# A two-layer model with routed experts on one core: the experts' weights by a DMA per tile, and the hidden layer computed already turned

## The chip, the cores and the metric

The kernel runs on one core of a Trainium2 chip. The metric is the device time of one execution in microseconds (us), from the host's runs of the whole program; the median of three runs stands for the kernel. Beside it one execution was recorded by the hardware profiler. Engines are TensorE (PE, with its weight loads as PEld), VectorE (DVE), ScalarE (ACT), GpSimd (POOL) and SyncE (SP), which here only issues DMAs. The names with a q (SPq, PEq) are the queues that feed them.

## The reference

Input are 4 sequences of 512 token ids, so 2048 tokens, which are 16 tiles of 128 rows. D is 256 columns.

```python
h = embed(x)                              # table rows, rounded to three values
h = h + attn0(layernorm(h))               # 16 heads, causal, output normalised
h = h + ffn0(layernorm(h))                # 8 experts, the best 2 for each token
h = h + attn1(layernorm(h))               # 16 heads, relative position bias
h = h + ffn1(layernorm(h))                # three layers with weights of +1 and -1

def ffn0(x):                              # x: 2048 x 256
    probs = softmax(x @ gate_w.T + gate_b)        # 8 experts
    gate = the two largest probs of a row, else 0
    h = relu(einsum('nd,edh->neh', x, w1) + b1)   # w1: 8 x 256 x 1024
    y = einsum('neh,eho->neo', h, w2) + b2        # w2: 8 x 1024 x 256
    return einsum('ne,neo->no', gate, y)
```

## The kernel before

The program is a sequence of stages, with a border at which all engines meet: `Stage` frees its semaphores at its end, and `begin` increments new ones and waits for all engines. Each stage has one block with a program per engine, tied by semaphores; the order within an engine is as written. The stages that matter here, in order, are the last part of the first attention (`rows_out_stage`, named attn0_out), `route_stage` (route), `experts_stage` (experts) and `combine_stage` (combine). The core of the first attention lies before, the second attention and the layers of signs behind them.

attn0_out projects the attention's rows, normalises and adds them. Its SP program has nothing to do with this: it issues the list `prefetch` (L1170). `tower` fills that list with w1 and w2 of all eight experts, one DMA of 1 MB for each of the 16, and b1c, the 32 KB of biases in pieces of 4 bytes. w1_all and w2_all stay on the chip until experts ends.

route normalises the rows (DVE L273 statistics, L294 rows; POOL L287 the inverse deviation), writes them to x_rows in DRAM, turns them on PE (L1377), multiplies by the gate's matrix (L1388), and then works out on DVE which two experts each token has and where its row goes. SP issues the gate's matrix and bias first (L1338, L1339), and PE's first instruction (L1367) waits for both. The result are 39 tiles of 128 rows, each with one expert: `tile_expert` names it, `gather_row` and `scatter_row` the rows to fetch and to write.

experts takes the 39 tiles, 0 to 38, with two slots (t % 2) for most buffers. For each tile POOL gathers the rows of x (L1574). PE turns them (`turn_x`, L1605) and ACT copies them out of PSUM into x_t. PE computes the hidden layer in rows (`hidden`, L1613: x_t is stationary and 512 columns of w1 stream, four matmuls, each of which is two instructions in f32). DVE copies its two halves to SBUF (L1699), PE turns it back in eight transposes (`turn_h`, L1625), ACT applies bias and Relu (L1674), and PE multiplies by w2 (`output`, L1632: 8 matmuls of 256 columns, 16 instructions). DVE adds b2 (L1707), and POOL scatters the rows into y_rows (L1590). In one turn of its loop PE does this:

```python
hidden(t, 1 - s, expert(t))
turn_x(t + 1, s, u + 1)
output(t - 1, s, expert(t - 1))
turn_h(t, 1 - s)
```

`expert(t)` loads the number of the tile's expert into a register (L1599), and it selects the part of w1_all or w2_all.

Of the kernel before, what the change touches and what calls it, by code (L numbers as in the profile page):

```python
# [17 lines left out]
P = 128  # L18
# [4 lines left out]
DC = D // P  # L23
# [1509 lines left out]
def experts_stage(nc, name, ident, wts, b1c, b2, tile_expert, gather_row, scatter_row, x_rows, y_rows, weights_in,  # L1533
# [8 lines left out]
    HALF = 512  # L1542
    with st:
        x_in = st.sb("x_in", [P, 2, D], F32)
        x_t = st.sb("x_t", [P, 2, DC, P], F32)
        h = st.sb("h", [P, 2, HIDDEN], F32)
        h_t = st.sb("h_t", [P, 2, HC, P], F32)
        y = st.sb("y", [P, 2, D], F32)
        b2r = st.sb("b2r", [P, EXPERTS, D], F32)
        ps_x = st.ps("x", [P, DC, P])  # L1550
        ps_h = [st.ps(f"h{i}", [P, HALF]) for i in range(2)]
        ps_t = [st.ps(f"t{i}", [P, HC // 2, P]) for i in range(2)]
        ps_y = st.ps("y", [P, D])
# [4 lines left out]
        t_ps, t_ready = st.sem("t_ps"), st.sem("t_ready")  # L1558
        y_ps, y_ready = st.sem("y_ps"), st.sem("y_ready")
        y_stored = [st.zero_sem(f"y_stored{s}") for s in range(2)]  # L1560
        w1, w2 = wts

        st.begin()
        with nc.Block() as block:
            @block.sync
            def _(sp):
                sp.dma_start(b2r[:], bass.AP(tensor=b2.tensor, offset=b2.offset, ap=[[0, P], [D, EXPERTS], [1, D]])
                             ).then_inc(loaded, 16)

# [27 lines left out]
            def _(pe):  # L1597
                def expert(t):
                    return pe.value_load(tile_expert[0:1, bass.ds(t, 1)], min_val=0, max_val=EXPERTS - 1)  # L1599

                def turn_x(t, s, u):
                    pe.wait_ge(x_loaded[s], 16 * u + 16)
                    pe.wait_ge(x_ready, count(t))
                    for c in range(DC):
                        last = nc.tensor.transpose(ps_x[:, c, :], x_in[:, s, c * P:(c + 1) * P], ident[:])  # L1605
# [22 lines left out]
                def output(t, s, e):  # L1628
                    pe.wait_ge(t_ready, count(t + 1))
                    pe.wait_ge(y_ready, count(t))  # L1630
                    for m in range(HC):
                        last = nc.tensor.matmul(ps_y[:], h_t[:, s, m, :],  # L1632
                                                w2[:, bass.ds(e, 1), m, :].rearrange("p a n -> p (a n)"),
                                                start=m == 0, stop=m == HC - 1)
                    last.then_inc(y_ps, 1)

                pe.wait_ge(weights_in, weights_all)
                turn_x(0, 0, 0)
                hidden(0, 0, expert(0))
                turn_x(1, 1, 0)  # L1640
                turn_h(0, 0)

                with pe.Fori(0, (n_tiles - 2) // 2) as u:
# [6 lines left out]
                for t in range((n_tiles - 2) // 2 * 2 + 1, n_tiles):  # L1650
                    hidden(t, t % 2, expert(t))
                    if t + 1 < n_tiles:
                        turn_x(t + 1, (t + 1) % 2, (t + 1) // 2)
                    output(t - 1, (t - 1) % 2, expert(t - 1))
                    turn_h(t, t % 2)
                output(n_tiles - 1, (n_tiles - 1) % 2, expert(n_tiles - 1))

            @block.scalar
            def _(act):
                act.wait_ge(weights_in, weights_all)  # L1660

                def step(t, s):
                    act.wait_ge(x_ps, count(t + 1))
                    act.wait_ge(h_ps, count(2 * t))
                    nc.scalar.activation(x_t[:, s, :, :], ps_x[:], ACT.Copy).then_inc(x_ready, 1)  # L1665

                def relu(t, s, after_first=True):
                    e = act.value_load(tile_expert[0:1, bass.ds(t, 1)], min_val=0, max_val=EXPERTS - 1)
                    if after_first:
                        act.wait_ge(y_ps, count(t - 1))  # L1670
                    for m in range(HC):
                        if m % (HC // 2) == 0:
                            act.wait_ge(t_ps, count(2 * t + m // (HC // 2) + 1))
                        last = nc.scalar.activation(h_t[:, s, m, :], ps_t[m // (HC // 2)][:, m % (HC // 2), :],  # L1674
                                                    ACT.Relu, bias=b1c[:, bass.ds(e * HC + m, 1)])
                    last.then_inc(t_ready, 1)


                step(0, 0)
                step(1, 1)  # L1680
                relu(0, 0, False)
                with act.Fori(0, (n_tiles - 2) // 2) as u:
                    for s in range(2):
                        t = 2 * u + s + 1
                        step(t + 1, s)
                        relu(t, 1 - s)
                for t in range((n_tiles - 2) // 2 * 2 + 1, n_tiles):
                    if t + 1 < n_tiles:
                        step(t + 1, (t + 1) % 2)
# [3 lines left out]
            def _(dve):  # L1693
                dve.wait_ge(loaded, count(16))

                def rows_of_hidden(t, s):
                    for half in range(2):
                        dve.wait_ge(h_ps, count(2 * t + half + 1))
                        nc.vector.tensor_copy(h[:, s, half * HALF:(half + 1) * HALF], ps_h[half][:]  # L1699
                                              ).then_inc(h_ready, 1)  # L1700

                def rows_of_output(t, s, u, first=False):
                    e = dve.value_load(tile_expert[0:1, bass.ds(t, 1)], min_val=0, max_val=EXPERTS - 1)
                    dve.wait_ge(y_ps, count(t + 1))
                    if first is False:
                        dve.wait_ge(y_stored[s], 16 * u)
                    nc.vector.tensor_tensor(y[:, s, :], ps_y[:],  # L1707
# [3 lines left out]
                def step(u, first):  # L1711
                    for s in range(2):
                        t = 2 * u + s + 1
                        dve.wait_ge(t_ps, count(2 * t - 2))
                        rows_of_hidden(t, 1 - s)
                        rows_of_output(t - 1, s, u, first)

                rows_of_hidden(0, 0)
                step(0, True)
                with dve.Fori(1, (n_tiles - 1) // 2) as u:  # L1720
                    step(u, False)
                for t in range((n_tiles - 1) // 2 * 2 + 1, n_tiles):
                    dve.wait_ge(t_ps, count(2 * t - 2))
                    rows_of_hidden(t, t % 2)
# [232 lines left out]
def tower(nc, x, L0_tok_weight, L0_attn_Wq, L0_attn_bq, L0_attn_Wk, L0_attn_bk, L0_attn_Wv, L0_attn_bv,  # L1957
# [9 lines left out]
    with ExitStack() as forever:  # L1967
# [29 lines left out]
        with ExitStack() as ctx:  # L1997
            wts = [ctx.enter_context(nc.sbuf_tensor("w1_all", [P, EXPERTS, DC, HIDDEN], F32)),
# [54 lines left out]
```

## Time and profile before

| | |
|---|---|
| median of 3 runs | 1375.7 us (1375.25 to 1380.56) |
| profiled execution | 1377.16 us |
| its span, first to last instruction | 1375.4 us |
| mean granted TensorE clock | 0.922 of full speed |
| busy: PE, PEld, DVE, ACT, POOL | 1051.7, 696.5, 726.0, 612.1, 218.5 us |
| moved by DMA | 128.20 MB |

The time of the profiled execution is the span and what lies around it. Busy PE is a share of time with matmuls in flight, not of peak. A DMA share of 1 means that all 16 DMA engines of the core have work.

### The profile page before, as it was taken

The page shows a single profiled execution, that of the slowest core. Times are in us where ns is not written, and L with a number is a line of the kernel's source. Part 1 is how long each engine was busy: PE and PEld are TensorE (multiplying, and loading weights), DVE is VectorE, ACT ScalarE, POOL GpSimd, SP SyncE. Part 2 cuts the span into 40 slices and gives each one's busy share as a digit, 9 for nine tenths or more (in the row PEclk, how much of TensorE's full clock was granted, in tenths as well). Part 3 has the DMA queues.
Part 4 walks back from the last instruction along what each step waited for, and adds up shares of the span by engine and source line. Part 5 has one row for each costly group of instructions (what it writes and reads, how often), then busy time and mean ns, then how long its engine had stood idle before and what let it go on. Part 6 is the DMA issues. An engine that isn't in the chain of part 4 may idle for free. (4 is left out here: it accounts for less than half of the span.)

```text
span 1375.4 us, 23247 instructions
## 1 busy us (share of the span) xinstructions
PE 1051.7 (76%) x7542; PEld 696.5 (51%) x7543; DVE 726.0 (53%) x1984; ACT 612.1 (45%) x1153; POOL 218.5 (16%) x321
## 2 busy tenths in 40 slices
PE   0005658888705499999999708699999998699998
PEld 0004523333505276676677507467777776445554
DVE  2357557777364422222222158488888886634432
ACT  2444316666401023323333235399999997322221
POOL 5002005333320122222222101030000000100000
PEclk9999959999955699999999959799999999899999
DMA  9962955300591101100111047742121000100000
GB/s 352 427 275 94 275 134 145 88 25 2 180 315 57 46 31 33 35 31 31 38 31 31 23 149 229 198 137 62 34 67 28 2 2 22 34 0 16 15 15 16
DMA packets 71419, 128.20 MB, mean 93 GB/s; under 512 B 18460, under 2 KB 58980, under 8 KB 68004
## 3 DMA queue, kind: packets, MB, share of 16 engines
q1 hardware_dynamic: 66820, 114.76, 26.0%
q0 software_dynamic: 4512, 12.33, 2.8%
q8 instruction: 49, 0.80, 0.3%
q14 instruction: 38, 0.31, 0.1%
HBM read 92.40 MB, written 34.47 MB: 92 GB/s over the span
## 5 line engine op out<-in xcount | busy, mean ns | idle before, releaser
L1041 ACT ACTIVATE attn_core_prob<-attn_core_neg,attn_core_row_min 128x512 f32<-128x512 f32 x256 | 176.7, 721 | 27.8 <-DVE attn_core_row_min L1085 25.9
L1085 DVE CUSTOM_DVE_ANT_0 attn_core_neg<-attn_core_ps_s,neg_rel 128x512 f32<-128x512 f32 x256 | 168.7, 685 | 32.3 <-PE attn_core_ps_s L985 32.2
L994 PE MATMUL attn_core_ps_t<-ident,attn_core_prob 128*128 128x128 f32 x1024 | 162.6, 282 | 12.1 <-ACT attn_core_prob L1041 12.0
L994 PEld LDWEIGHTS attn_core_ps_t<-ident,attn_core_prob 128*128 128x128 f32 x1024 | 118.3, 142 | 58.6 <-ACT attn_core_prob L1041 44.7
L1674 ACT ACTIVATE experts_h_t<-experts_ps_t,b1c 128x128 f32<-128x128 f32 x312 | 84.9, 383 | 136.1 <-PE experts_ps_t L1625 136.1
L1613 PE MATMUL experts_ps_h<-w_all,experts_x_t 128*128 x312 | 142.6, 600 | 1.2 <-ACT experts_x_t L1665 0.6
L1632 PE MATMUL experts_ps_y<-w_all,experts_h_t 128*128 x624 | 141.2, 379 | 2.1 <-ACT experts_h_t L1674 2.1
L879 DVE CUSTOM_DVE_ANT_0 attn_core_junk<-attn_core_ps_s,neg_causal 128x384 bf16<-128x384 f32 (+3 forms) x256 | 113.7, 486 | 43.0 <-PE attn_core_ps_s L754 41.8
L1632 PEld LDWEIGHTS experts_ps_y<-w_all,experts_h_t 128*128 128x128 f32 x624 | 115.6, 190 | 16.9 <-issue 2.8
L1699 DVE COPY experts_h<-experts_ps_h 128x512 f32<-128x512 f32 x78 | 54.0, 692 | 129.9 <-PE experts_ps_h L1613 129.9
L835 ACT ACTIVATE attn_core_prob_t<-attn_core_ps_t 128x1024 f32<-128x1024 f32 (+1 forms) x96 | 83.9, 878 | 68.5 <-PE attn_core_ps_t L778 67.3
L985 PE MATMUL attn_core_ps_s<-attn_k,attn_q 96*128 96x512 bf16 x256 | 99.1, 388 | 2.7 <-PEq L82 2.3
L1832 PE MATMUL signs_ps_layer<-signs_ga_hi,signs_wb 128*128 128x512 f16 x256 | 97.0, 379 | 0.0
L1832 PE MATMUL signs_ps_layer<-signs_ga_lo,signs_wb 128*128 128x512 f16 x256 | 97.0, 379 | 0.0
L1094 DVE COPY attn_core_prob_t<-attn_core_ps_t 128x512 f32<-128x512 f32 x128 | 87.8, 686 | 0.9 <-PE attn_core_ps_t L994 0.9
L1613 PEld LDWEIGHTS experts_ps_h<-w_all,experts_x_t 128*128 128x128 f32 x312 | 57.0, 193 | 59.0 <-issue 59.0
L754 PE MATMUL attn_core_ps_s<-attn_k,attn_q 96*128 96x384 bf16 (+3 forms) x256 | 71.2, 326 | 15.7 <-DVE attn_core_mins L879 12.1
L1707 DVE TENSOR_TENSOR experts_y<-experts_ps_y,experts_b2r 128x256 f32<-128x256 f32 x39 | 16.6, 425 | 125.3 <-PE experts_ps_y L1632 125.3
L1049 ACT ACTIVATE attn_core_prob_t<-attn_core_ps_t 128x512 f32<-128x512 f32 x128 | 75.1, 587 | 1.3
L1590 POOL DMA_INDIRECT y_rows<-experts_y,scatter_row x39 | 38.5, 987 | 228.4 <-DVE experts_y L1707 228.4
L251 PE MATMUL embed_ps_pmean<-embed_total,embed_ones 128*128 128x1 f32 x2 | 0.6, 346 | 94.6 <-DVE embed_total L222 94.6
L731 POOL TENSOR_SCALAR_AFFINE_SELECT attn_core_prob_t<-attn_core_prob_t 128x256 f32<-128x256 f32 (+1 forms) x96 | 46.3, 483 | 164.8 <-ACT attn_core_prob_t L835 164.6
(240 smaller groups left out, 1691.7 us busy)
## 6 DMA issues: line engine op xcount, KB each, us to landing
embed_ring<-in_L_tok_weight SPq DMA_DIRECT2D x16, 2000.0 KB, 14.9
w_all<-in_L_ffn_w SPq DMA_DIRECT2D x16, 1024.0 KB, 13.1
qk_scratch<-attn_qk_parts SPq DMA_DIRECT2D x32, 384.0 KB, 4.6
attn_q<-qk_scratch SPq DMA_DIRECT2D x6, 1536.0 KB, 10.3
attn_k<-qk_scratch SPq DMA_DIRECT2D x6, 1536.0 KB, 15.8
qk_scratch<-attn_qk_parts SPq DMA_DIRECT2D x32, 256.0 KB, 4.5
qk_scratch<-attn_qk_parts SPq DMA_DIRECT2D x32, 128.0 KB, 5.3
combine_y<-y_rows SPq DMA_DIRECT2D x4, 1024.0 KB, 10.0
```

The source lines that it names most:

```text
L835: nc.scalar.activation(prob_t[:, step % RING, heads[0]:heads[-1] + 1, 0:width].rearrange("p (x y) t -> p x y t", x=2), ps_t[fill % 2][:, : ...
L879: nc.vector.tensor_tensor_reduce(junk[:, n % JUNK, 0:width], scores_of(step, j), neg_causal[:, SEQ - width:], 1.0, BIG, ALU.add, ALU.min, ...
L985: nc.tensor.matmul(ps_s[n % 2][:, 0:width[i]], q[b % 2][:, h, i * P:(i + 1) * P], k[b % 2][:, h, 0:width[i]], start=True, stop=True).then_ ...
L994: last = nc.tensor.transpose(ps_t[slot][:, kt * P:(kt + 1) * P], prob[:, slot, kt * P:(kt + 1) * P], ident[:])
L1041: nc.scalar.activation(prob[:, slot, 0:width[i]], neg[:, slot, 0:width[i]], ACT.Exp, bias=row_min[:, slot:slot + 1], scale=-1.0).then_inc( ...
L1049: nc.scalar.activation(prob_t[:, n // 4 % 2, n % 4, 0:width[i]], ps_t[slot][:, 0:width[i]], ACT.Copy).then_inc(act_copied, 1)
L1085: nc.vector.tensor_tensor_reduce(neg[:, slot, 0:width[i]], ps_s[n % 2][:, 0:width[i]], neg_bias[:, lo:lo + width[i]], 1.0, BIG, ALU.add, A ...
L1094: nc.vector.tensor_copy(prob_t[:, n // 4 % 2, n % 4, 0:width[i]], ps_t[slot][:, 0:width[i]]).then_inc(dve_copied, 1)
L1613: last = nc.tensor.matmul(ps_h[half][:], x_t[:, s, c, :], w1[:, bass.ds(e, 1), c, half * HALF:(half + 1) * HALF].rearrange("p a n -> p (a ...
L1632: last = nc.tensor.matmul(ps_y[:], h_t[:, s, m, :], w2[:, bass.ds(e, 1), m, :].rearrange("p a n -> p (a n)"), start=m == 0, stop=m == HC - 1)
L1674: last = nc.scalar.activation(h_t[:, s, m, :], ps_t[m // (HC // 2)][:, m % (HC // 2), :], ACT.Relu, bias=b1c[:, bass.ds(e * HC + m, 1)])
L1832: last = nc.tensor.matmul(ps[m % 4][:], w[:, k, m * P:(m + 1) * P], src[x][:, k, :], start=k == 0 and x == 0, stop=k == chunks - 1 and x == 1)
```

## The change

The weights of the experts are no longer loaded ahead of the stage: the list in `tower` keeps only b1c, and w1_all and w2_all are gone. In experts SP loads w1 and w2 of each tile's expert into one of two slots, w1_of and w2_of, by a DMA of 1 MB each, so 78 of them, also where two tiles in a row have the same expert. It reads the expert's number into a register (`value_load`). From tile 2 on, w1 of tile t waits until the hidden layer of tile t-2 is done, and w2 of tile t until the output of tile t-2 is done. PE waits for the weights of its tile in `hidden` and `output`.

The hidden layer is computed already turned: 128 columns of w1 are stationary and the 128 rows of x_t stream, 16 matmuls a tile (32 instructions). Its copy h and `turn_h` are gone, and ACT applies the Relu to the matmuls' result itself. The copy of x_t goes from ACT to DVE. ps_x, ps_h and ps_y have two slots each.

```diff
-        h = st.sb("h", [P, 2, HIDDEN], F32)
         h_t = st.sb("h_t", [P, 2, HC, P], F32)
+        w1_of = st.sb("w1_of", [P, 2, DC, HIDDEN], F32)
+        w2_of = st.sb("w2_of", [P, 2, HC, D], F32)
...
+        FIRST, LAST = 3, (n_tiles - 2) // 2 * 2 + 1
+        TURNS = (LAST - FIRST) // 2
...
+                def weights_of(t, s, free=True):
+                    e = sp.value_load(tile_expert[0:1, bass.ds(t, 1)], min_val=0, max_val=EXPERTS - 1)
+                    if not free:
+                        sp.wait_ge(h_ps, count(2 * t - 2))
+                    sp.dma_start(w1_of[:, s], w1[bass.ds(e, 1)].rearrange("a (c p) n -> p (a c) n", p=P)
+                                 ).then_inc(w1_in[s], 16)
+                    if not free:
+                        sp.wait_ge(y_ps, count(t - 1))
+                    sp.dma_start(w2_of[:, s], w2[bass.ds(e, 1)].rearrange("a (c p) n -> p (a c) n", p=P)
+                                 ).then_inc(w2_in[s], 16)
+
+                for t in range(FIRST):
+                    weights_of(t, t % 2, t < 2)
+                with sp.Fori(1, TURNS + 1) as u:
+                    for s in range(2):
+                        weights_of(2 * u + s + 1, 1 - s, False)
+                for t in range(LAST, n_tiles):
+                    weights_of(t, t % 2, False)
...
-                def hidden(t, s, e):
+                def hidden(t, s, u, first=False):
+                    pe.wait_ge(w1_in[s], 16 * u + 16)
                     pe.wait_ge(x_ready, count(t + 1))
-                    pe.wait_ge(h_ready, count(2 * t))
+                    if not first:
+                        pe.wait_ge(h_ready, count(t - 1))
                     for half in range(2):
-                        for c in range(DC):
-                            last = nc.tensor.matmul(
-                                ps_h[half][:], x_t[:, s, c, :],
-                                w1[:, bass.ds(e, 1), c, half * HALF:(half + 1) * HALF].rearrange("p a n -> p (a n)"),
-                                start=c == 0, stop=c == DC - 1)
+                        for m in range(PER_BANK):
+                            at = (half * PER_BANK + m) * P
+                            for c in range(DC):
+                                last = nc.tensor.matmul(
+                                    ps_h[s][half][:, m, :],
+                                    w1_of[:, s, c, at:at + P],
+                                    x_t[:, s, c, :], start=c == 0, stop=c == DC - 1)
                         last.then_inc(h_ps, 1)
...
-                def turn_h(t, s):
-                    pe.wait_ge(t_ready, count(t))
-                    for half in range(2):
-                        pe.wait_ge(h_ready, count(2 * t + half + 1))
-                        for m in range(HC // 2):
-                            at = (half * HC // 2 + m) * P
-                            last = nc.tensor.transpose(ps_t[half][:, m, :], h[:, s, at:at + P], ident[:])
-                        last.then_inc(t_ps, 1)
...
+                with pe.Fori(1, TURNS + 1) as u:
                     for s in range(2):
                         t = 2 * u + s + 1
-                        hidden(t, 1 - s, expert(t))
+                        hidden(t, 1 - s, u + s)
                         turn_x(t + 1, s, u + 1)
-                        output(t - 1, s, expert(t - 1))
-                        turn_h(t, 1 - s)
+                        output(t - 1, s, u)
...
-            loads = [(on_chip[:, e], w[e].rearrange("(c p) n -> p c n", p=P), weights_in)
-                     for e in range(EXPERTS) for on_chip, w in zip(wts, (L0_ffn_w1, L0_ffn_w2))]
+            loads = []
             b1c = ctx.enter_context(nc.sbuf_tensor("b1c", [P, EXPERTS * HC], F32))
             loads.append((b1c[:], L0_ffn_b1.rearrange("e (m p) -> p (e m)", p=P), weights_in))
```

## Rows read from the trace of the kernel before

**Rows 1.** The page: engines' busy time; DMA share in 40 slices of the span.
```profile
PE 1051.7 (76%) x7542; PEld 696.5 (51%) x7543; DVE 726.0 (53%) x1984; ACT 612.1 (45%) x1153; POOL 218.5 (16%) x321
...
DMA  9962955300591101100111047742121000100000
```

**Rows 2.** Windows: stretch, length, busy of each engine, granted clock, DMA share, GB/s.
```profile
365.00:400.00 35.00, 14.41 (x74) 12.17 (x72) 25.04 (x84) 2.17 (x4) 5.64 (x8) 0.77 1.06 376
392.60:401.00 8.40, 0.00 (x0) 0.00 (x0) 0.00 (x0) 0.00 (x0) 0.00 (x0) 0.50 1.07 370
...
424.00:431.00 7.00, 6.97 (x34) 6.87 (x32) 0.00 (x0) 1.09 (x2) 0.00 (x0) 0.50 0.00 0
484.00:779.00 295.00, 295.00 (x1257) 205.36 (x1255) 66.76 (x112) 94.37 (x332) 70.54 (x72) 1.00 0.10 32
787.40:789.40 2.00, 0.00 (x0) 0.00 (x0) 0.00 (x0) 0.00 (x0) 0.00 (x0) 1.00 0.19 66
789.40:791.00 1.60, 0.00 (x0) 0.00 (x0) 0.00 (x0) 0.00 (x0) 0.00 (x0) 0.71 0.00 0
```

**Rows 3.** Timeline of experts: start, duration, engine, line; one turn of PE, the end.
```profile
484.29 3.60 PE L1613 MATMUL experts_ps_h<-w_all,experts_x_t 128*128 x8
487.73 0.38 PE L1605 MATMUL experts_ps_x<-ident,experts_x_in 128*128 128x128 f32 x2
487.95 3.62 PE L1632 MATMUL experts_ps_y<-w_all,experts_h_t 128*128 x16
491.40 1.04 PE L1625 MATMUL experts_ps_t<-ident,experts_h 128*128 128x128 f32 x8
492.14 2.18 ACT L1674 ACTIVATE experts_h_t<-experts_ps_t,b1c 128x128 f32<-128x128 f32 x8 [3.51 <-PE experts_ps_t L1625]
...
771.69 3.60 PE L1613 MATMUL experts_ps_h<-w_all,experts_x_t 128*128 x8
...
781.69 3.72 PE L1632 MATMUL experts_ps_y<-w_all,experts_h_t 128*128 x16 [2.07 <-ACT experts_h_t L1674]
```

**Rows 4.** Timeline of the border between attn0_out and route, brackets: idle before, releaser.
```profile
390.88 1.66 DVE L1262 SCALAR_TENSOR_TENSOR resid<-attn_out_y,attn_out_rstd,resid 128x256 f32<-128x256 f32 x4
397.05 4.03 SPq L1170 DMA_DIRECT2D b1c<-in_L_ffn_b  x1
403.80 6.43 SPq L1338 DMA_DIRECT2D route_gw<-in_L_ffn_gate_w  x1
...
407.03 1.38 DVE L294 TENSOR_SCALAR rows<-resid,route_mv,route_rstd 128x256 f32<-128x256 f32 x4
...
409.91 1.35 DVE L294 TENSOR_SCALAR rows<-resid,route_mv,route_rstd 128x256 f32<-128x256 f32 x4
...
413.11 0.38 PE L1367 MATMUL route_ps_c<-ident,route_gw 8*128 8x8 f32 x2 [32.09 <-DMA route_gb<-in_L_ffn_gate_b]
```

**Rows 5.** Timeline of PE in route, and a group with its mean ns.
```profile
413.76 3.68 PE L1377 MATMUL route_ps_x<-ident,rows 128*128 128x128 f32 x16 [0.27 <-ACT route_gw_t L1414]
...
420.22 2.32 PE L1388 MATMUL route_ps_l<-route_gw_t,route_x_t 128*128 128x8 f32 x16
...
424.13 6.83 PE L1388 MATMUL route_ps_l<-route_gw_t,route_x_t 128*128 128x8 f32 x32
...
438.91 0.64 PE L1397 MATMUL route_ps_c<-route_both,route_ones 128*128 128x128 f32 x2
L1397 PE MATMUL route_ps_c<-route_both,route_ones 128*128 128x128 f32 x2 | 0.6, 421 | 0.0
```

**Rows 6.** A DMA issue (us to landing) and the timeline of combine's first DMAs.
```profile
experts_b2r<-in_L_ffn_b SPq DMA_DIRECT2D x1, 1024.0 KB, 4.7
...
796.64 2.62 SPq L1743 DMA_DIRECT2D combine_y<-y_rows  x4
...
802.16 1.71 ACT L1751 ACTIVATE combine_second<-combine_y,gates 128x256 f32<-128x256 f32 x4 [20.61 <-DMA combine_y<-y_rows]
```

**Rows 7.** Timeline of PE at the start of experts, first hidden layer.
```profile
468.48 5.74 PE L1613 MATMUL experts_ps_h<-w_all,experts_x_t 128*128 x8 [0.61 <-ACT experts_x_t L1665]
```

More of the change, by code:

```diff
@@ L1541, in experts_stage @@
     n_tiles = tile_expert.shape[1]
-    HALF = 512
+    PER_BANK = HC // 2
     with st:
@@ L1597, in _, with turn_x @@
             def _(pe):
-                def expert(t):
-                    return pe.value_load(tile_expert[0:1, bass.ds(t, 1)], min_val=0, max_val=EXPERTS - 1)
-                def turn_x(t, s, u):
+                def turn_x(t, s, u, first=False):
                     pe.wait_ge(x_loaded[s], 16 * u + 16)
-                    pe.wait_ge(x_ready, count(t))
+                    if not first:
+                        pe.wait_ge(x_ready, count(t - 1))
                     for c in range(DC):
-                        last = nc.tensor.transpose(ps_x[:, c, :], x_in[:, s, c * P:(c + 1) * P], ident[:])
+                        last = nc.tensor.transpose(ps_x[s][:, c, :], x_in[:, s, c * P:(c + 1) * P], ident[:])
@@ L1631, in output @@
+                        last.then_inc(h_ps, 1)
+                def output(t, s, u, first=False):
+                    pe.wait_ge(w2_in[s], 16 * u + 16)
+                    pe.wait_ge(h_ready, count(t + 1))
+                    if not first:
+                        pe.wait_ge(y_ready, count(t - 1))
                     for m in range(HC):
-                        last = nc.tensor.matmul(ps_y[:], h_t[:, s, m, :],
-                                                w2[:, bass.ds(e, 1), m, :].rearrange("p a n -> p (a n)"),
+                        last = nc.tensor.matmul(ps_y[s][:], h_t[:, s, m, :],
+                                                w2_of[:, s, m, :],
@@ L1634, in output @@
                                                 start=m == 0, stop=m == HC - 1)
                     last.then_inc(y_ps, 1)
[L1637 to L1643, printed above, removed]
+                turn_x(0, 0, 0, True)
+                turn_x(1, 1, 0, True)
+                hidden(0, 0, 0, True)
+                for t in range(1, FIRST):
+                    hidden(t, t % 2, t // 2, t < 2)
+                    turn_x(t + 1, (t + 1) % 2, (t + 1) // 2)
+                    output(t - 1, (t - 1) % 2, (t - 1) // 2, t < 3)
@@ L1652, in _ @@
+                for t in range(LAST, n_tiles):
+                    hidden(t, t % 2, t // 2)
                     if t + 1 < n_tiles:
                         turn_x(t + 1, (t + 1) % 2, (t + 1) // 2)
-                    output(t - 1, (t - 1) % 2, expert(t - 1))
-                    turn_h(t, t % 2)
-                output(n_tiles - 1, (n_tiles - 1) % 2, expert(n_tiles - 1))
+                    output(t - 1, (t - 1) % 2, (t - 1) // 2)
+                output(n_tiles - 1, (n_tiles - 1) % 2, (n_tiles - 1) // 2)
@@ L1694, in _, with x_from_psum @@
                 dve.wait_ge(loaded, count(16))
[L1696 to L1700, printed above, removed]
+                def x_from_psum(t, s, first=False):
+                    dve.wait_ge(x_ps, count(t + 1))
+                    if not first:
+                        dve.wait_ge(h_ps, count(2 * t - 2))
+                    nc.vector.tensor_copy(x_t[:, s, :, :], ps_x[s][:]).then_inc(x_ready, 1)
                 def rows_of_output(t, s, u, first=False):
@@ L2006, in tower @@
                         scatter_row, x_rows)
-            experts_stage(nc, "experts", ident, wts, b1c, L0_ffn_b2, tile_expert, gather_row, scatter_row,
+            experts_stage(nc, "experts", ident, L0_ffn_w1, L0_ffn_w2, b1c, L0_ffn_b2, tile_expert, gather_row, scatter_row,
                           x_rows, y_rows, weights_in, 16 * len(loads))
```

77 lines of the change are left out of this document (30 added, 47 removed).

## The prediction, made before the changed kernel had run

> **What bounds the kernel now.** I read the page first [rows 1]: TensorE (PE) is busy for 76% of the span, and the DMA engines are full only in short stretches. The change touches one of them, experts, and two quiet stretches ahead of it, so I went on by stages: windows for clock and DMA, then the timeline at the borders.
>
> Inside experts PE alone sets the pace. From 484 to 779 us it is busy for 295.0 of 295.0 us at granted clock 1.00, while the DMA share is 0.10 [rows 2]. One tile is hidden 3.44, turn_x 0.22 and output 3.45 us, start to start, and the period is (771.69 - 484.29) / 36 = 7.98 us, which leaves 0.87 for turn_h [rows 3].
>
> Ahead of it the prefetch bounds. The last arithmetic of attn0_out ends at 392.54 us; SP then still issues prefetches until 401.08, and the next stage starts at 403.8 [rows 4]. [...] Then the gate's matrix, behind the prefetch in the same queue, takes 6.43 us to be issued, and PE starts route at 413.11, though the first normalised rows were there at 408.41 [rows 4].
>
> **Border of attn0_out and route: -8.6 us.** With 16 DMAs of 1 MB gone, only b1c is left. Its 4.03 us of issue [rows 4] start near 360 and lie beside PE and VectorE (DVE) work until 392.5. From the end of SP's work to route's first instruction are 403.80 - 401.08 = 2.7 us; I keep them and let the end of DVE's work take SP's place: 392.54 + 2.7 = 395.2. The bounds are -8.0 and -9.2 (another border gap of half a microsecond).
>
> **Inside route: -2.8 us.** Now the gate's matrix is there early, and the rows decide: those of the first sequence end 4.6 us after the stage's start (408.41 - 403.80), those of the second 7.5 [rows 4]. Before, PE started its turns at +10.0 and ran without a gap to 430.96, +27.2 [rows 5]. After, the first turn runs at +4.6 and the second at +7.5. From there 15.4 us are left (17.2 less the first turn's 1.8), if the granted clock is raised as early as before: +22.9. If it stays at its lower level (1.2 GHz), I count turns at 1.7 us (8 x 213 ns) and four sets of logits at 3.5 us (half of 6.83 [rows 5]): 7.5 + 3 x 1.7 + 4 x 3.5 = +26.6. The gain lies between 0.6 and 4.3; I take 2.8 as near the middle. The chain of DVE that follows is as before.
>
> **Hidden layer and turn_h.** Removed: 4 matmuls of 512 columns and 8 transposes a tile, two copies of 692 ns on DVE. Added: 16 matmuls of 128 columns with weights as the stationary operand, each two instructions. Streaming is the same 32 x 128 = 8 x 512 columns, 3.44 us. What can be dearer is loading 32 stationary tiles in place of 8. The route rows price it: 32 such loads beside matmuls of only 8 columns take 6.83 us at clock 0.50, 213 ns each [rows 2, 5], so 107 ns at full clock. A matmul of 128 f32 columns after another (L1397) starts 0.22 us after it at the low clock (0.64 us for two, less 421 ns for one) [rows 5], 110 ns at full clock, so the load lies beside the streaming. That gives 32 x 0.110 = 3.5 us. Upper bound: 16 loads in 2.32 us at a clock partly lowered, 0.145 us, or 4.6 us for the layer. Lower: 3.41. PE's work per tile becomes p = 3.5 + 0.22 + 3.45 + 0.05 for its waits = 7.25 us (bounds 7.1 and 8.4).
>
> ScalarE (ACT) keeps 8 Relus, 2.18 us [rows 3], and gives its copy of x_t to DVE; DVE has two instructions of 0.4 us a tile. Neither is near 7 us, and both finish a tile before PE needs them. PE's register loads of the expert vanish; they cost nothing, since PE had no gap.
>
> **Weights by DMA.** At the end of output(t-2), call it E, SP may issue w2(t) and then w1(t+1) (hidden(t-1) is done by then). w1(t+1) is the last of this burst and is needed first. Its landing after E, D, is: fixed 1.9 us (b2r's 1.05 MB took 4.7 from issue [rows 6], less 1.05/0.376), 2.10 MB at 376 GB/s [rows 2] = 5.6, and for the gather and scatter of a tile, share 0.10 [rows 2] of 7.98 = 0.8, about 0.7 of which meets the burst: D = 8.2 us. SP's value_load and second issue lie beside w2's 2.8 us. If the queues meet less, D = 7.5; by combine, whose first 1.05 MB came at 802.16, 5.5 us after its issue at 796.64 [rows 6], the fixed part is 2.7 and D = 9.1.
>
> Hidden(t+1) starts at the later of E + D and the end of output(t-1), and the next E is p after the start of hidden(t). So the gap between starts alternates p and D, the mean period is (p + D) / 2 = (7.25 + 8.2) / 2 = 7.73 us, and PE idles 0.95 us in every second tile. 36 x (7.73 - 7.98) = **-9.0 us**, between 36 x (7.25 - 7.98) = -26 and 36 x (8.4 - 7.98) = +15. The gathers on the other queue have two tiles of time; w2 lands 5 us after E and is needed after more than 7.
>
> **Start and end of the stage.** b2r, w1(0), w2(0), w1(1), w2(1) now queue from 462.1, 2.8 us each, with gathers between: w1(0) at some 470.5, hidden(0) at half clock until 476 (it took 5.74 us before, 3.60 at full clock [rows 3, 7]), w1(1) at 476, hidden(1) and output(0) until 483.5, where hidden(2) can start; before it was 484.29 [rows 3]: **-0.8** (bounds -3 and +2; w1(2), issued after hidden(0), lands near 482). At the end, from the start of hidden(38): before 781.69 + 3.72 - 771.69 = 13.7 us, with turn_h and a wait of 2.07 for the Relus [rows 3]; now 3.5 + 3.45 + 3.7 = 10.65, as the Relus lie under output(37): **-3.1**.
>
> **Sum.** -8.6 - 2.8 - 9.0 - 0.8 - 3.1 = -24.3 us. The profiled execution took 1377.16 us (span 1375.4 plus 1.8 around it), so 1352.9; the median of the runs, 1375.7, lies 1.5 lower: **1351.4 us**.
>
> **Rivals.**
> (a) *The transfers hide fully*: D at most 7.25. For it: 10% DMA share before, and bursts with breaks between them. Against: 2.10 MB alone take 5.6 us and b2r's fixed part is 1.9, together 7.5. Period 7.25: 17.3 us less, **1334 us**. The Trainium skill, "DMA: Bandwidth & Descriptors", section on the anatomy of one DMA, fits a DMA as 2.0 us plus bytes over 436 GB/s; an estimate by it is 6.8 us for the burst and so this rival. The trace agrees on the fixed part (1.9) and not on the rate (376).
> (b) *Loads of stationary tiles show*: 0.145 us a pair, p = 8.4, the transfers then hidden. For it: each matmul of 128 columns is no longer than its load. Against: the pair in L1397. Period 8.4: +15.1 in place of -9.0, **1375.5 us**, no change.
> (c) *The transfers are slower, and the kernel too*: the gathers move 32 GB/s at share 0.10 [rows 2], some 308 GB/s at a full share; with that rate and combine's fixed part, D = 2.7 + 6.8 + 0.8 = 10.3, period 8.8, **1389 us**. The loss begins where the period is 7.98 + 15.3/36 = 8.41, D = 9.6; by 0.5% from D = 9.9. Against: the 376 GB/s are for the very same rows of w1 and w2.
> (d) *The clock falls in the waits*. The first hidden layer, at partly low clock, took 5.74 us against 3.60 [rows 3, 7]; 18 such waits would cost 18 x 2.1 = 38 us: **1389 us**. Against: after the last output PE is idle from 785.4 and the clock is still 1.00 in 787.4 to 789.4, and 0.71 only after that [rows 2]; the waits here last 1 us. The Trainium skill, "TensorE: Matmul & The Clock Gate", section on HAM oscillation, tells of a kernel with few columns that lost its clock in every wait for a DMA; no run here shows that yet.
> (e) *The border does not move*, because something else held it: 11.4 us less gain, **1363 us**.
>
> **How the numbers follow.** A change under 0.5% (6.9 us) can't be told from none. Forecast 0.55, its own range 1340 to 1367 (D from 7.6 to 9.1); (a) 0.15, (b) 0.12, (c) 0.10, (d) 0.04, (e) 0.04. Faster: 0.55 + 0.15 + 0.04 = 0.74; (b) is same, 0.12; (c) and (d) slower, 0.14. The range of 1332 to 1378 takes in (a), (b) and (e), and leaves out (c) and (d).
>
> **What would show it.** Route starts near 395 and PE's first matmul there no longer waits for the gate; hidden's 32 matmuls span 3.5 us; starts of hidden alternate gaps of about 7.25 and 8.2 us, each long one ended by a DMA into w1_of; DMA share in the stage some 0.8; clock 1.00. A wait for w2_of, a stretch of hidden over 4 us, or landings of the bursts above 9.6 us would make the forecast wrong.

## The result: 1.1% slower, where 1.8% faster was forecast

The changed kernel took 1392.7 us (median of 4 runs, 1387.96 to 1397.69), the kernel before beside it 1376.4 (4 runs). The ratio is 1.0113, with a 95% interval of 1.0072 to 1.0155. Its profiled execution took 1397.69 us, 20.5 more than that of before, with a span of 1395.9; it is the slowest of the four, and the medians differ by 16.3 us. The forecast was 1351.4, range 1332 to 1378: wrong in sign and outside its range.

The page of the changed kernel, its busy times and its DMA share by slices, stands against [rows 1].

```profile
PE 1043.0 (75%) x8166; PEld 757.7 (54%) x8166; DVE 688.3 (49%) x1945; ACT 600.6 (43%) x1114; POOL 218.4 (16%) x321
...
DMA  9963855300110877788887644761212000100000
```

PE has 8.7 us less to do, and yet the kernel is 20 us longer: PE waits. The DMA peak ahead of route (slices 11 and 12, a 5 and a 9 before) is gone, and experts shows 0.7 to 0.8 in its place.

The timeline of the border and of PE in route answers to [rows 4, 5] (start, duration, engine, line; in brackets the idle time before and who ended it).

```profile
391.06 1.67 DVE L1262 SCALAR_TENSOR_TENSOR resid<-attn_out_y,attn_out_rstd,resid 128x256 f32<-128x256 f32 x4
395.31 0.30 SPq L1338 DMA_DIRECT2D route_gw<-in_L_ffn_gate_w  x1
...
400.06 1.94 PE L1377 MATMUL route_ps_x<-ident,rows 128*128 128x128 f32 x8 [1.50 <-DVE rows L294]
...
414.61 6.83 PE L1388 MATMUL route_ps_l<-route_gw_t,route_x_t 128*128 128x8 f32 x32
```

Route starts at 395.31, 8.5 us earlier, and PE begins its turns with the first rows. The last logits end at 421.44, 26.1 after the stage's start (27.2 before): PE stayed at the low clock.

The timeline of PE in experts answers to [rows 3, 7].

```profile
460.84 0.69 PE L1623 MATMUL experts_ps_x<-ident,experts_x_in 128*128 128x128 f32 x2 [11.59 <-DMA experts_x_in<-x_rows,gather_row]
463.58 0.69 PE L1623 MATMUL experts_ps_x<-ident,experts_x_in 128*128 128x128 f32 x2 [2.05 <-DMA experts_x_in<-x_rows,gather_row]
...
476.78 3.73 PE L1635 MATMUL experts_ps_h<-experts_x_t,experts_w_of 128*128 128x128 f32 x32
...
487.30 5.46 PE L1635 MATMUL experts_ps_h<-experts_x_t,experts_w_of 128*128 128x128 f32 x32 [3.11 <-DMA experts_w_of<-in_L_ffn_w]
...
492.81 3.62 PE L1647 MATMUL experts_ps_y<-experts_w_of,experts_h_t 128*128 128x256 f32 x16
496.27 3.73 PE L1635 MATMUL experts_ps_h<-experts_x_t,experts_w_of 128*128 128x128 f32 x32
499.84 0.38 PE L1623 MATMUL experts_ps_x<-ident,experts_x_in 128*128 128x128 f32 x2
500.06 3.62 PE L1647 MATMUL experts_ps_y<-experts_w_of,experts_h_t 128*128 128x256 f32 x16
506.01 3.83 PE L1635 MATMUL experts_ps_h<-experts_x_t,experts_w_of 128*128 128x128 f32 x32 [2.34 <-DMA experts_w_of<-in_L_ffn_w]
...
792.92 3.73 PE L1635 MATMUL experts_ps_h<-experts_x_t,experts_w_of 128*128 128x128 f32 x32
796.49 7.07 PE L1647 MATMUL experts_ps_y<-experts_w_of,experts_h_t 128*128 128x256 f32 x32
```

Hidden is 3.57 us from start to start (496.27 to 499.84), turn_x 0.22, output 3.46: p = 7.25, as forecast. At first every second hidden layer waits for its w1, 2 to 3 us. Later the waits spread: from 580 to 715 us nearly every hidden layer waits, 0.3 to 1.9 us, so there are 28 waits and not 18. Two gaps between starts, taken together, stay at 16.6 to 17.8 us wherever the clock stays up. From hidden(2) at 476.78 to hidden(38) at 792.92 are 316.1 us, a period of 8.78, against 287.4 and 7.98. The waits of PE for these weights are one row (total us, times, longest), and windows of the stage answer to [rows 2] (columns as there):

```profile
PE experts_ps_h L1635 <- DMA experts_w_of<-in_L_ffn_w: 41.9, 28, 3.1
```

```profile
484.00:780.00 296.00, 257.26 (x1690) 234.88 (x1690) 28.85 (x68) 77.36 (x272) 66.59 (x68) 0.98 0.79 268
487.30:492.60 5.30, 5.30 (x33) 5.30 (x34) 0.00 (x0) 1.14 (x4) 0.53 (x1) 0.68 1.02 365
496.50:499.00 2.50, 2.50 (x25) 2.50 (x24) 0.42 (x1) 0.65 (x3) 1.31 (x2) 1.00 0.49 84
499.00:504.50 5.50, 4.68 (x27) 3.92 (x26) 0.85 (x2) 1.63 (x6) 0.65 (x1) 1.00 1.03 377
```

In the middle of a burst DMA moves 377 GB/s at a full share; in its first 2.5 us it moves 84. The second window is a hidden layer at a granted clock of 0.68, partly at the lower of the two levels. The timeline of SP shows one burst, w2 (L1579) and then w1 (L1575); below it the group of w2's issues between 500 and 700 us with their times from issue to landing, then that of w1's.

```profile
496.46 0.37 SPq L1579 DMA_DIRECT2D experts_w_of<-in_L_ffn_w  x1
498.07 0.38 SPq L1575 DMA_DIRECT2D experts_w_of<-in_L_ffn_w  x1
```

```profile
L1579 SPq DMA_DIRECT2D experts_w_of<-in_L_ffn_w x23: 372/373/373, 503.7 to 693.8; - x23
...
DMA to landing us min/median/max: 5.4/5.7/6.6
```

```profile
L1575 SPq DMA_DIRECT2D experts_w_of<-in_L_ffn_w x23: 377/378/382, 505.1 to 695.1; - x23
...
DMA to landing us min/median/max: 7.2/7.7/8.5
```

The output that ends at 492.81 + 3.62 = 496.43 frees its slot; w2 is issued at 496.46, w1 at 498.07, w1 lands some 7.7 later, and hidden starts at 506.01: 9.58 us from the end of the output. The end that the prediction counts from lies 0.16 earlier (the next hidden starts there, at 496.27), so in its terms D = 9.74, where it had 8.2.

**Where 20.5 us went** (profiled executions): border -8.5; route and the start of experts -1.2 (462.10 - 403.80 = 58.3 against 452.39 - 395.31 = 57.1); from the start of experts to hidden(2) +2.2 (24.4 against 22.2); the loop +28.7; its tail -3.1 (803.56 - 792.92 = 10.6 against 13.7); the stages behind, which nothing changed, +2.4.

### The profile page after: what moved, and what is told of

The parts are those of the page before. It is cut to its first block and busy times, and to the rows that moved or that the text cites. A ratio compares the mean times of both kernels' runs of the same rounds, so it can differ in the third digit from the quotient of the medians.

```text
span 1395.9 us, 23816 instructions
## 1 busy us (share of the span) xinstructions
PE 1043.0 (75%) x8166; PEld 757.7 (54%) x8166; DVE 688.3 (49%) x1945; ACT 600.6 (43%) x1114; POOL 218.4 (16%) x321
## 5 line engine op out<-in xcount | busy, mean ns | idle before, releaser
L1683 ACT ACTIVATE experts_h_t<-experts_ps_h,b1c 128x128 f32<-128x128 f32 x312 | 88.9, 368 | 286.2 <-PE experts_ps_h L1635 286.2
L1635 PE MATMUL experts_ps_h<-experts_x_t,experts_w_of 128*128 128x128 f32 x1248 | 156.3, 286 | 41.9 <-DMA experts_w_of<-in_L_ffn_w 41.9
L1635 PEld LDWEIGHTS experts_ps_h<-experts_x_t,experts_w_of 128*128 128x128 f32 x1248 | 151.1, 201 | 53.4 <-issue 49.1
L1647 PE MATMUL experts_ps_y<-experts_w_of,experts_h_t 128*128 128x256 f32 x624 | 141.0, 379 | 0.0
L1647 PEld LDWEIGHTS experts_ps_y<-experts_w_of,experts_h_t 128*128 128x128 f32 x624 | 115.8, 191 | 13.9
L1703 DVE COPY experts_x_t<-experts_ps_x 128x256 f32<-128x256 f32 x39 | 16.5, 424 | 196.6 <-PE experts_ps_x L1623 196.6
L754 PE MATMUL attn_core_ps_s<-attn_k,attn_q 96*128 96x384 bf16 (+3 forms) x256 | 71.0, 324 | 15.3 <-DVE attn_core_mins L879 11.7
```

The costliest lines, as they stand in the source:

```text
L1635: last = nc.tensor.matmul(ps_h[s][half][:, m, :], w1_of[:, s, c, at:at + P], x_t[:, s, c, :], start=c == 0, stop=c == DC - 1)
L1647: last = nc.tensor.matmul(ps_y[s][:], h_t[:, s, m, :], w2_of[:, s, m, :], start=m == 0, stop=m == HC - 1)
L1683: last = nc.scalar.activation(h_t[:, s, m, :], ps_h[s][m // PER_BANK][:, m % PER_BANK, :], ACT.Relu, bias=b1c[:, bass.ds(e * HC + m, 1)])
```

## The experiments

Theory A: the loop is a round of waits. The end of output(t-2) releases a burst of two DMAs, and w1(t+1), needed first, is the last of it; so each long gap is the length of that round, and what w1 stands behind decides. Theory B: the transfers as such are too slow for a tile's time, and 2.36 MB a tile (weights and rows) don't fit into 7.25 us beside PE's work. Variants of both, where an expectation names them, say what makes the round so long: SP's reading of the expert's number, or the rows on the other queue.

**e1: w1 a tile earlier, ahead of w2.** The same 78 DMAs; w1(t+1) is issued when hidden(t-1) is done, not at the end of the output behind it. (The comments behind # are not in the kernel.)

```diff
-                        weights_of(2 * u + s + 1, 1 - s, False)
+                        t = 2 * u + s + 1
+                        first_of(t + 1, s)       # value_load, wait h_ps, dma_start w1
+                        second_of(t, 1 - s)      # value_load, wait y_ps, dma_start w2
```

> The changed kernel with SP's order turned round: w1 of tile t+1 is issued as soon as the hidden layer of tile t-1 is done, 3.7 us earlier than now, and w2 of tile t after it. Theory A, the loss sits in the loop from the end of an output over the issue to the landing (10 us) and back: PE's waits for w1 vanish, starts of hidden come every 7.25 to 7.5 us, and the kernel takes some 1345 us. Theory B, the DMA engines can't deliver the 2.1 MB of weights and 0.26 MB of rows faster than they did (277 GB/s over the stage): the period stays near 2.36 / 0.277 = 8.5 us and the time between 1382 and 1393 us.

Measured: 1340.2 us, ratio to before 0.9740 (0.9702 to 0.9779). Its timeline, PE and SP, and its waits for w1:

```profile
563.17 3.73 PE L1649 MATMUL experts_ps_h<-experts_x_t,experts_w_of 128*128 128x128 f32 x32
...
570.41 1.83 PE L1649 MATMUL experts_ps_h<-experts_x_t,experts_w_of 128*128 128x128 f32 x15
```

```profile
559.83 0.38 SPq L1578 DMA_DIRECT2D experts_w_of<-in_L_ffn_w  x1
563.51 0.38 SPq L1585 DMA_DIRECT2D experts_w_of<-in_L_ffn_w  x1
```

```profile
PE experts_ps_h L1649 <- DMA experts_w_of<-in_L_ffn_w: 0.8, 1, 0.8
```

The starts lie 7.24 us apart through the whole loop (the second row is cut at the edge of the view), the two weights are issued half a period apart, and PE waits for w1 once. The same bytes fit, at 321 GB/s over 484 to 742 us. B falls, though with little room: the DMA share of that stretch is 0.95.

**e4: weights loaded for tiles 0 and 1 only.** The loop of SP stops there, and PE's waits for weights are for the first landing of a slot. What it leaves out: from tile 2 on a tile is computed with the weights of tile 0 or 1.

```diff
-                for t in range(FIRST):
-                    weights_of(t, t % 2, t < 2)
-                with sp.Fori(1, TURNS + 1) as u:
...
+                for t in range(2):
+                    weights_of(t, t)
```

> The changed kernel with weights loaded for tiles 0 and 1 only; all later tiles use what lies in the two slots, so most of the output is computed with other experts' weights. It takes away every transfer of weights but four. Both theories: the period is PE's own, 7.25 us, against 8.78 in the changed kernel; 36 x 1.53 = 55 us less than the profiled run of the changed kernel, about 1340 us. If the period stays above 7.6 us, the turned hidden layer itself costs more than its instructions in the loop's timeline.

Measured: 1337.9 us (2 runs), ratio 0.9719 (0.9674 to 0.9764). One row of PE:

```profile
585.99 3.73 PE L1630 MATMUL experts_ps_h<-experts_x_t,experts_w_of 128*128 128x128 f32 x32
```

The next starts at 593.24, 7.25 later. With the transfers gone the loop is no faster than e1's, so e1's transfers are hidden, and nothing of the turned hidden layer comes on top of p.

**e3: w2 of all experts on the chip, w1 per tile.** Eight DMAs of w2 are issued in route behind the rows' stores; SP's loop has only w1.

```diff
-                    if not free:
-                        sp.wait_ge(y_ps, count(t - 1))
-                    sp.dma_start(w2_of[:, s], w2[bass.ds(e, 1)].rearrange(...)).then_inc(w2_in[s], 16)
...
-                    pe.wait_ge(w2_in[s], 16 * u + 16)
+                    e = pe.value_load(tile_expert[0:1, bass.ds(t, 1)], min_val=0, max_val=EXPERTS - 1)
```

> The changed kernel with w2 of all experts on chip (8 MB, fetched in route behind the stores of x_rows), and only w1 by a DMA per tile, issued when the hidden layer of tile t-2 is done. Theory A: w1 has 10.9 us from issue to use and needs some 7, so PE never waits; period 7.25 us, and with the gain at the border 1376 - 11 - 26 - 3 = 1336 us. Theory B (delivery at 277 GB/s): 1.31 MB a tile take 4.7 us, so no wait either. The two agree here; a period above 7.5 us would speak against both, for a cost of the turned hidden layer that the loop's rows don't show.

Measured: 1335.9 us, ratio 0.9704 (0.9668 to 0.9739). Its w1, alone in the queue:

```profile
L1576 SPq DMA_DIRECT2D experts_w_of<-in_L_ffn_w x28: 377/380/382, 500.4 to 696.0; - x28
...
DMA to landing us min/median/max: 4.8/5.0/5.6
```

The period is 7.25. Alone, 1 MB of w1 lands 5.0 us after its issue.

**e10: the burst of the changed kernel with its two DMAs swapped.** Both are still issued at the end of output(t-2), but w1(t+1) first.

```diff
                 def first_of(t, s, free=False):
...
-                        sp.wait_ge(h_ps, count(2 * t - 2))
+                        sp.wait_ge(y_ps, count(t - 2))
```

(against e1, whose order in SP's loop it keeps)

> The changed kernel with the two DMAs of a burst swapped: at the end of output(t-2) SP issues w1(t+1) and then w2(t), neither earlier than in the changed kernel. Theory A (a loop of issue and landing): w1 is the first of the burst and lands some 6 us after the end of the output, less than PE's 7.25, and w2 at about 10 us has 11 until it is needed; PE never waits, period 7.25, about 1340 us. Theory B (the engines can't deliver more in this pattern): as the changed kernel, 1386 to 1393 us.

Measured: 1342.1 us, ratio 0.9738 (0.9699 to 0.9777). The group of its w1:

```profile
L1578 SPq DMA_DIRECT2D experts_w_of<-in_L_ffn_w x27: 377/378/378, 504.6 to 693.3; - x27
...
DMA to landing us min/median/max: 5.3/5.4/6.4
```

w1 lands in 5.4 us, and w2 behind it in 8.3 (7.3 to 10.1), which is in time, since w2 is needed a hidden layer later. All but two of its gaps are at most 7.4 us. Releasing w1 earlier isn't needed: the order inside the burst makes nearly the whole difference: 1392.7 to 1342.1 us by the swap, 1340.2 with the earlier release too. A is shown.

**e5: no register.** SP loads always expert 3 and reads no number. What it leaves out: all tiles use one expert's weights.

```diff
-                    e = sp.value_load(tile_expert[0:1, bass.ds(t, 1)], min_val=0, max_val=EXPERTS - 1)
+                    e = 3
```

> The changed kernel with SP loading expert 3's weights for every tile: same bytes and order, but no read of the expert's number between the issue of w2 and that of w1 (most tiles get a wrong expert's weights). In the changed kernel w1 is issued 1.3 to 1.6 us after w2. Theory A1, the transfer of w2 covers that (2.8 us): D stays near 10 us, period 8.7, time 1385 to 1393 us. Rival A2, the late second issue is what makes D 10 and not 8.2 us: D falls by about 1 us, the period by 0.5, the time to some 1372 us.

Measured: 1386.0 us, ratio 1.0062 (1.0040 to 1.0084). w1 is now issued 0.5 to 0.8 us behind w2 instead of 1.4 to 1.6, and lands so much later:

```profile
L1575 SPq DMA_DIRECT2D experts_w_of<-in_L_ffn_w x23: 367/491/500, 504.8 to 691.8; - x23
...
DMA to landing us min/median/max: 8.0/8.4/8.8
```

Nearly all of SP's reading lies beside w2's transfer, as the prediction had it. The loop is 784.75 - 475.97 = 308.8 us, 7.4 less than in the changed kernel. Its two clock falls cost 4.2 us against 6.5 for four, which is 2.3 of that; the other 5 us are 0.3 us less in each of the 18 pairs of gaps, as much as the reading can have cost D.

**e6: no gathers from tile 2 on.** POOL only signals; tiles reuse the first rows gathered.

```diff
+                gather_first = gather
+                def gather(t):
+                    nc.gpsimd.sem_inc(x_go[t % 2], 16)
```

> The changed kernel with the rows of x gathered for tiles 0 and 1 only; later tiles use those rows again, so their output is wrong. It takes the gather's 0.13 MB a tile off the DMA engines, the scatter stays. If the small transfers of the other queue stretch the bursts of weights (theory A3), D falls by 0.4 us for the bytes and by up to 1 us where they also delay the burst's last pieces: period 8.3 to 8.5, time 1372 to 1382 us. If they don't matter, 1388 to 1393 us.

Measured: 1382.6 us, ratio 1.0036 (1.0010 to 1.0062; its runs spread from 1377.6 to 1389.3). Two gaps together are now about 16.6 us instead of 17.0: a gather's 0.13 MB at 377 GB/s is 0.35 us. The time lies between the two that were expected, and D fell by the bytes alone.

**e9: no gathers and no scatters from tile 2 on.** Two DMAs in route fill y_rows with the normalised rows; the output of most tiles is computed but not stored. The stages behind see those rows.

```diff
-                    pool.indirect_dma_start(out=y_rows, in_=y[:, t % 2, :], in_offset=None, ...)
+                    if t < 2:
+                        pool.indirect_dma_start(out=y_rows, in_=y[:, t % 2, :], in_offset=None, ...)
+                    else:
+                        nc.gpsimd.sem_inc(y_go[t % 2], 16)
```

> The changed kernel without gather and scatter from tile 2 on (y_rows is filled in route from the normalised rows instead, so the output is wrong): in experts only the weights move. In the changed kernel D, from the end of an output to PE's restart, is 9.85 us where 8.2 were forecast, of which 0.7 were for rows. Theory A3, the rows of the other queue stretch the burst's start and its last pieces: D falls to 8.2 us or less, the period to 7.75, the time to some 1355 us. Rival, they cost their bytes alone: D 9.1 to 9.2, period 8.2, some 1370 us.

Measured: 1369.7 us, ratio 0.9934 (0.9912 to 0.9957). Of the 23 us less than the changed kernel, 8.8 aren't the loop's: combine's first DMA is issued 2.5 us after the last output's end, as no scatter stands before it, and 11.3 in the changed kernel. The expected 1370 us was for the loop alone, so that it was met is partly luck. In the loop, issues and landings of w2 and w1:

```profile
L1584 SPq DMA_DIRECT2D experts_w_of<-in_L_ffn_w x24: 372/373/373, 502.8 to 693.6; - x24
...
DMA to landing us min/median/max: 5.2/5.4/5.6
```

```profile
L1580 SPq DMA_DIRECT2D experts_w_of<-in_L_ffn_w x24: 377/380/382, 504.1 to 695.1; - x24
...
DMA to landing us min/median/max: 6.8/7.2/7.8
```

Two gaps together are about 16.45 us, so D = 9.2: the rows cost some 0.6 us, the time of their bytes (forecast 0.7), and the weights alone need 9.2 where the prediction had 7.5. This run, not the gathers, holds the missed term. One burst in windows:

```profile
568.95:569.95 1.00, 0.00 (x0) 0.00 (x0) 0.42 (x1) 0.00 (x0) 0.00 (x0) 1.00 0.06 25
569.95:570.95 1.00, 0.91 (x8) 0.91 (x9) 0.00 (x0) 0.00 (x0) 0.00 (x0) 1.00 0.56 143
570.95:573.45 2.50, 2.50 (x25) 2.50 (x24) 0.00 (x0) 1.14 (x4) 0.00 (x0) 1.00 1.22 360
573.45:574.45 1.00, 1.00 (x9) 0.95 (x9) 0.21 (x1) 0.44 (x2) 0.00 (x0) 1.00 0.76 190
574.45:576.45 2.00, 2.00 (x11) 1.77 (x10) 0.21 (x1) 0.70 (x3) 0.00 (x0) 1.00 0.92 379
576.45:577.45 1.00, 1.00 (x6) 0.62 (x4) 0.00 (x0) 0.00 (x0) 0.00 (x0) 1.00 0.26 107
```

w2 is issued at 568.95. For a microsecond next to nothing moves and in the second 143 GB/s. Then w2 runs at 360, the change to w1 at 190, w1 at 379, and the last microsecond at 107. So the rate of 376 GB/s is about right in the middle of each transfer; what the sum lacked is at the start, the change and the end. In the kernel before, b2r's second microsecond moved more (gathers included):

```profile
463.10:464.10 1.00, 0.00 (x0) 0.00 (x0) 0.00 (x0) 0.00 (x0) 0.78 (x1) 0.50 0.86 238
```

**e7: w2 in pieces of 8 KB.** A partition takes 8 rows of w2 in a row, so the hidden layer takes every eighth column of w1 as stationary, and b1c is dealt out the same way.

```diff
-                    sp.dma_start(w2_of[:, s], w2[bass.ds(e, 1)].rearrange("a (c p) n -> p (a c) n", p=P)
+                    sp.dma_start(w2_of[:, s], w2[bass.ds(e, 1)].rearrange("a (p c) n -> p (a c) n", p=P)
...
-                                    w1_of[:, s, c, at:at + P],
+                                    w1_of[:, s, c, half * PER_BANK + m::HC],
```

> The changed kernel with w2 read in runs of 8 KB for each partition in place of 1 KB (the hidden units are dealt to the partitions the other way, and PE takes each 128 columns of w1 with a step of 8). Theory A4, the 1 KB pieces slow the burst: D falls by 0.5 us or more, the time by at least 9 us, to below 1383. If only bytes and fixed parts count, D and the time stay (1388 to 1393 us). A step of 8 in the stationary operand could cost on PE; that would show as a hidden layer longer than 3.57 us.

Measured: 1489.4 us, ratio 1.0825 (1.0796 to 1.0854), a miss with a reason of its own. PE and its loads:

```profile
570.56 7.67 PE L1634 MATMUL experts_ps_h<-experts_x_t,experts_w_of 128*128 128x128 f32 x32
578.07 0.38 PE L1623 MATMUL experts_ps_x<-ident,experts_x_in 128*128 128x128 f32 x2
```

```profile
570.34 7.69 PEld L1634 LDWEIGHTS experts_ps_h<-experts_x_t,experts_w_of 128*128 128x128 f32 x32
```

A load with a step of 8 columns takes 7.51 / 32 = 0.235 us in place of 0.112, and the period becomes 11.18, with no wait for weights left. For D it says little. In seven bursts of this loop w2 lands 4.9 to 5.2 us after its issue, where e9's in 1 KB pieces took 5.4. But w1 behind it, which is what D counts, lands 8.1 to 9.8 us after w2's issue, 8.9 in the mean, where the changed kernel took about 9.2: a gain smaller than that spread and than the 0.5 expected.

**e2: the kernel before, its prefetch moved.** The 16 DMAs of weights are issued in route, behind the rows' stores; nothing else changes.

```diff
+                for on_chip, dram, arrived in prefetch:
+                    sp.dma_start(on_chip, dram).then_inc(arrived, 16)
                 sp.wait_ge(rows_stored, count(16 * SEQS))
```

> The kernel before, with one thing changed: the prefetch of w1 and w2 is issued in route, behind the gate's matrix and the four stores of x_rows. Theory A: the stage border held attn0_out for the prefetch's issue, and the gate's matrix came late; route starts near 395 and experts near 451 us, and since 16.8 MB at 376 GB/s need 45 us from about 408, the weights are there by 455 to 457, when PE wants them: 1376 - 11 = 1365 us. Rival: the prefetch only moves the wait, to the end of route or the start of experts: 1372 to 1378 us.

Measured: 1368.8 us, ratio 0.9938 (0.9918 to 0.9958), 8.4 us less. Timeline of SP, then of PE at the start of experts:

```profile
396.16 0.29 SPq L1338 DMA_DIRECT2D route_gw<-in_L_ffn_gate_w  x1
...
408.59 37.14 SPq L1345 DMA_DIRECT2D w_all<-in_L_ffn_w  x16
453.40 0.34 SPq L1569 DMA_DIRECT2D experts_b2r<-in_L_ffn_b  x1
```

```profile
460.59 0.66 PE L1607 MATMUL experts_ps_x<-ident,experts_x_in 128*128 128x128 f32 x2 [10.51 <-DMA experts_x_in<-x_rows,gather_row]
461.86 6.74 PE L1615 MATMUL experts_ps_h<-w_all,experts_x_t 128*128 x8 [0.61 <-ACT experts_x_t L1667]
```

The border's gain is there without any per-tile load (route starts 7.6 us earlier). A part is given back: the first gathers now queue behind the end of the prefetch, and hidden(0) starts 8.5 us after the stage (461.86 - 453.40), where it was 6.4 (468.48 - 462.10).

**e8: e3, with b2 fetched in route as well.** To free the gathers at the start of experts.

```diff
-        b2r = st.sb("b2r", [P, EXPERTS, D], F32)
...
+            loads.append((b2r[:], bass.AP(tensor=L0_ffn_b2.tensor, offset=L0_ffn_b2.offset,
+                                          ap=[[0, P], [D, EXPERTS], [1, D]]), weights_in))
```

> The kernel of e3 with b2's 1 MB fetched in route as well, behind w2, so that the first gathers and w1(0) don't queue with it at the start of experts. There PE waited 10.5 and 2.0 us for rows of x. The gathers land some 3 us earlier: 1336 - 3 = 1333 us; if they wait for w1(0) and w1(1) instead, no change, 1335 to 1337 us.

Measured: 1335.7 us, ratio 0.9701 (0.9680 to 0.9722): the same as e3 (1335.9). In the profiled executions the start of experts did gain: from PE's turning matmuls at the end of route (449.61; 447.00 in e3) to hidden(2) (475.18; 474.77) are 25.6 us against 27.8. But this one reached route 2.6 us later (397.43 against 394.83), behind stages that the edit does not touch, and the medians show no gain. Why not stays open.

## Why the prediction was wrong, step by step

- **Border**, forecast -8.6: right, -8.5. The gain is that of the moved prefetch, not of loads per tile: e2 has 7.6 us of it without them. Rival (e) falls.
- **Inside route**, forecast -2.8 (0.6 to 4.3 of gain): the stage ends 1.2 us sooner relative to its start. The branch of the lower clock came about; it gave logits at +26.6, measured +26.1. With two branches worked out, I took their middle instead of one of them.
- **PE's work a tile**, forecast p = 7.25: right to 0.01 us (e1, e3, e4), with a little luck in its parts: hidden is 3.57 and not 3.5, and the 0.05 for waits did not come. Rival (b) falls.
- **D, the time from the end of an output to the landed w1: this step failed.** Forecast 8.2, bounds 7.5 and 9.1; measured 9.6 from the output's last instruction, 9.7 to 9.85 in the prediction's terms. The size of one term was wrong, its fixed part: 1.9 us, measured 3.6. I took 1.9 from b2r, one DMA alone in its queue [rows 6], which besides reads the same 8 KB for every partition, and added bytes for two DMAs. e9 prices two without rows: 9.2 in place of 7.5. Of these 1.7 us, about 0.55 is at the ends: 0.16 until the output's last matmul has ended, a few hundredths to w2's issue, some 0.25 from landing to the next matmul, and 0.1 because a hidden layer behind a wait takes 3.67 us (506.01 to 509.68) and not 3.57. The other 1.15 is in the transfers: from w2's issue to w1's landing are some 1.45 us plus 7.2, so 8.65, against 7.5. In e9's windows the change of transfers costs an estimated 0.5 us ((376 - 190) / 376 of a microsecond) and the second microsecond, against b2r's, 0.25 ((238 - 143) / 376); the rest is the slow end. Why start, change and end are slow stays open. SP's reading cost at most 0.3 (e5), the rows their bytes (e9), and longer pieces for w2 no more than about 0.3 (e7).
- **The formula** (p + D) / 2 held: (7.25 + 9.85) / 2 = 8.55, times 36 is 307.8 us. Four clock falls add 6.5, together 314.3; measured 316.1, the rest in the longest gaps (10.52 first, 10.41 near the end). What the round fixes is the sum of two gaps, p + D; I had them alternate, and they did so only where no wait had spread to the other. D = 9.85 alone turns the -9.0 into +20.5. I had written that the loss begins at D = 9.6. With the other terms as measured (-8.2 us in place of -15.3) it begins at 9.2, a tenth above my upper bound.
- **The bound of D was the deeper fault.** Both ends came from the landing of the first DMA in its queue, with bytes added for a second. Yet the kernel before has a row for a second: of combine's four DMAs, issued from 796.64, ACT waits for the second until 804.73.

```profile
804.73 1.71 ACT L1751 ACTIVATE combine_second<-combine_y,gates 128x256 f32<-128x256 f32 x4 [0.86 <-DMA combine_y<-y_rows]
```

That is 8.1 us for 2.10 MB with no gathers or scatters beside it, where b2r's fixed part gives 7.5; with 0.7 for the rows and the ends above it comes to some 9.2, an estimate. With D = 10.3 reckoned as a rival of 0.10, the chance of loss was too small: the slope is 18 us of time for each us of D.

- **Start of the stage**, forecast -0.8: +2.2, just past its bound of +2. The first rows came at 460.84, and PE waited 11.6 and 2.05 us for them. That b2r and the first weights, issued ahead, held them up is likely; e8, without b2r there, cut the waits from 10.55 and 2.04 (e3) to 9.88 and 0.69.
- **Tail**, forecast -3.1: right.
- **Rival (a)**, hidden transfers, 1334: wrong for this order, and what e1, e3 and e10 reach (1340, 1336, 1342). The estimate of 6.8 us from the Trainium skill, "DMA: Bandwidth & Descriptors", anatomy of one DMA, does not agree with these bursts: they took 8.65 us from w2's issue to w1's landing even without rows. The section measures single DMAs issued by GpSimd, and these are two issued by SP, so the difference does not speak against its fit; the step from one case to the other was mine.
- **Rival (c)**, slower transfers, 1389: nearest in time, with (d), and wrong in its cause. Its rate of 308 GB/s isn't there in the middle of a burst (377; 360 and 379 in e9), and the rows cost only their bytes.
- **Rival (d)**, the clock: true in part. I had priced it for all waits or none; 4 of 18 hidden layers behind a wait of over a microsecond ran in 5.46 us in place of 3.83, 1.63 each. The Trainium skill, "TensorE: Matmul & The Clock Gate", section on HAM oscillation, describes such losses; the trace agrees that waits for a DMA bring them, and shows that here most waits did not. They may also make the runs of this kernel spread: the fastest of the four, 1388.0 us, has the highest mean granted clock, 0.925, and the slowest, 1397.7, the lowest, 0.918; that is not shown further.

## What to carry to other kernels

When two transfers are released together, issue first the one that is needed first: the swap alone was worth 50 us here. Price a burst of queued DMAs from rows with two in the queue (combine's second was such a row), or give the bound room for what no row shows, and multiply a round of waits by how often it runs before you set a chance. Where a change bundles an easy gain (a prefetch out of a border's way) with a new dependence, work out each for itself: e3, with w2 kept on the chip and w1 loaded per tile, beats both kernels, the one before by 3.0%.

## What the hardware showed that I had not expected

- A stationary f32 operand of 128 columns with a step of 8 takes 0.235 us a load, against 0.112 with adjacent columns (e7).
- The clock did not fall at a fixed length of wait. In the changed kernel, e5, e6 and e9 it fell in 11 hidden layers, after waits of 1.86 to 3.64 us; after others of up to 3.00 us it stayed at its upper level (2.4 GHz).
- A gather of 128 rows landed 6.6 us after its issue (5.9 to 7.5) in the changed kernel's loop, beside the bursts of weights, and 2.8 in the loop of the kernel before; the two tiles of slack hid that.
